# Decoder layer on eight cores: a reordering of small TensorE stages behind the last batch

## What was changed

In the drain, `fold_keys` goes from behind steps B + 4 and B + 5 to behind B + 2 and B + 3, and ScalarE's copy of w_eff from B + 6 to B + 4. The first pair's four key products are spread one to a step over B + 5 to B + 8 (they were two each behind B + 7 and B + 8). Of the second pair's, the first two go from behind B + 10 to behind B + 11, the last step, and the other two from behind B + 11 to behind the second pair's scores; their gelus on ScalarE follow them. In every step, ScalarE's copy of p2T goes ahead of its copies of nmT, oT and x1T.

```diff
-            def gelu(p):
-
-                for ch in range(4):
+            def gelu(p, channels):
+
+                for ch in channels:
                     act.wait_ge(s2["ot_ps"], 4 * p + ch + 1)
...
+                    b = i - 10
+                    if c == 6 and live(b):
+                        act.wait_ge(s1["p2T_ps"], b + 1)
+                        wait(act, s1["x2T_ps"], upto(i - 12))
+                        wait(act, s1["pv2_ps"], b)
+                        copy(p2T[:, :], p2T_ps).then_inc(s1["p2T_ok"], 1)
                     if c == 6:
                         for lag, ps in ((3, "nmT_ps"), (7, "oT_ps"), (9, "x1T_ps")):
...
-                    b = i - 10
-                    if c == 6 and live(b):
-                        act.wait_ge(s1["p2T_ps"], b + 1)
-                        wait(act, s1["x2T_ps"], upto(i - 12))
-                        wait(act, s1["pv2_ps"], b)
-                        copy(p2T[:, :], p2T_ps).then_inc(s1["p2T_ok"], 1)
...
-                if i == B + 6:
+                if i == B + 4:
                     folded_keys()
                 if i == B + 9:
                     nc.scalar.preload_act_table_set("gelu_and_others")
-                    gelu(0)
+                    gelu(0, range(4))
                 if i == B + 11:
-                    gelu(1)
+                    gelu(1, range(2))
...
             scores(0)
             scores(1)
+            gelu(1, range(2, 4))
             nc.scalar.preload_act_table_set("exp_and_others")
...
-            FOLD_AT = {B + 4: [0], B + 5: [1]}
-            OWN_AT = {B + 7: [(0, 0), (0, 1)], B + 8: [(0, 2), (0, 3)], B + 10: [(1, 0), (1, 1)],
-                      B + 11: [(1, 2), (1, 3)]}
+            FOLD_AT = {B + 2: [0], B + 3: [1]}
+            OWN_AT = {B + 5: [(0, 0)], B + 6: [(0, 1)], B + 7: [(0, 2)], B + 8: [(0, 3)], B + 11: [(1, 0), (1, 1)]}
...
             pe.wait_ge(s2["weff_ok"], 1)
-            pe.wait_ge(s2["gel_ok"], 4 * PAIRS)
             pe.wait_ge(kout_in, 16 * JJ)
...
             scores(0)
+            pe.wait_ge(s2["gel_ok"], 4 + 2)
             scores(1)
+            own_products(1, 2)
+            own_products(1, 3)
+            pe.wait_ge(s2["gel_ok"], 4 * PAIRS)
             turn(0)
```

## The program it belongs to

```python
def reference(x, ctx, ...):
    # differential attention: 16 heads, two softmax maps each
    x = _layernorm(x + attn(x))
    # cross attention over 120 context rows
    scores = einsum('bqd,bkd->bqk', x, ctx)
    x = _layernorm(x + einsum('bqk,bkd->bqd', softmax(scores), ctx))
    # ffn: a batch norm over all rows of all 32 batches, then product keys
    mu, var = mean(x, axis=0), mean(square(x - mu), axis=0)
    xn = (x - mu) * rsqrt(var + eps) * gamma + beta
    q = xn @ w_q.T
    sim = einsum('pbnhd,hkpd->pbnhk', q, keys)      # then top 8 of 32, twice, top 8 of their sums
    o = einsum('bnd,bnhkd->bnhk', x, key_in[idx])
    o = gelu(o) * softmax(scores)
    x = _layernorm(x + einsum('bnhk,bnhkd->bnd', o, key_out[idx]))
```

## Where the time went without the edit

| what | value |
|---|---|
| median of 3 runs | 399.68 us (399.09 to 401.99) |
| the profiled execution's own time | 399.26 us |
| its span in the profile, slowest core | 397.1 us |
| spans of the eight cores | 392.5 to 397.1 us |
| PE busy | 328.7 us (83%) |
| DVE busy | 334.6 us (84%) |
| ACT busy | 266.2 us (67%) |
| POOL busy | 205.5 us (52%) |

### One profiled run, no edit

One profiled execution on the slowest core, in us unless ns is written; L12 is line 12 of the kernel. 1 busy time (PEld: TensorE's weight loads), 2 busy tenths in 40 slices (PEclk: granted clock), 3 DMA queues, 4 the chain that ended last, 5 costly groups with the idle time before them and its releaser, 6 DMA issues.

```text
span 397.1 us, 13162 instructions; the slowest of 8 cores (392.5 to 397.1 us)
## 1 busy us (share of the span) xinstructions
PE 328.7 (83%) x4684; PEld 206.0 (52%) x4687; DVE 334.6 (84%) x1123; ACT 266.2 (67%) x761; POOL 205.5 (52%) x593
## 2 busy tenths in 40 slices
PE   8799999999999999999999999999999730024574
PEld 3444555556555555556555555556587510024574
DVE  5178798999999999999999999997455489999795
ACT  3325799899998998899988999889723641003320
POOL 1112145566778668777777767877763210280221
PEclk9699999999999999999999999999966895555658
DMA  2863864557567544654455444420000200000001
GB/s 62 210 133 86 108 137 85 121 115 110 93 121 118 113 88 107 124 123 91 89 122 125 99 96 91 78 54 5 3 2 0 106 1 1 0 2 5 2 3 29
DMA packets 91816, 30.36 MB, mean 76 GB/s; under 512 B 76008, under 2 KB 91368, under 8 KB 91624
## 3 DMA queue, kind: packets, MB, share of 16 engines
q1 hardware_dynamic: 91608, 29.45, 36.9%
q10 hardware_dynamic: 144, 0.07, 0.1%
HBM read 11.94 MB, written 0.26 MB: 31 GB/s over the span
## 4 chain that ended last, share of the span: by engine, by line
PE 56%; DVE 13%; ACT 13%; issue 9%; POOL 5%; DMA 2%; SPq 1%; POOLq 0%; DVEq 0%; ACTq 0%
PE psum L1212 14%; PE psum L1161 9%; ACT qk_parts L559 5%; PE psum L1243 5%; ACT p L613 5%; PE psum L1173 4%; PE psum L1218 3%; DVE nmax L805 3%; PE psum L1274 3%; PE psum L1084 3%; PE psum L1237 2%; PE psum L1330 2%; POOL ylo L268 2%; DMA bias_t<-in_L_attn_b_proj 2%; PE psum L1256 2%
## 5 line engine op out<-in xcount | busy, mean ns | idle before, releaser
L805 DVE TENSOR_REDUCE nmax<-psum 128x4 f32<-128x512 f32 x256 | 171.8, 676 | 9.6 <-PE psum L1212 8.2
L613 ACT ACTIVATE p<-psum 128x512 f32<-128x512 f32 x256 | 148.1, 611 | 15.0 <-PE psum L1218 13.9
L1212 PE MATMUL psum<-k,q 32*128 32x128 bf16 x1024 | 91.6, 215 | 8.2 <-ACT p L613 4.7
L1218 PE MATMUL psum<-q,k 32*128 32x128 bf16 x1024 | 94.0, 216 | 0.6 <-ACT p L613 0.5
L1212 PEld LDWEIGHTS psum<-k,q 32*128 32x128 bf16 x1024 | 55.9, 92 | 70.4 <-issue 35.3
L1161 PE MATMUL psum<-p,vp 128*32 128x256 f32 x1024 | 68.7, 385 | 0.2 <-ACT p L613 0.2
L1218 PEld LDWEIGHTS psum<-q,k 32*128 32x128 bf16 x1024 | 56.0, 92 | 3.6 <-ACT p L613 2.0
L482 POOL TENSOR_TENSOR qk_parts<-qk_rest,qk_parts 128x128 bf16<-128x128 f32 x32 | 14.6, 457 | 68.0 <-ACT qk_parts L559 68.0
L559 ACT ACTIVATE qk_parts<-psum 128x384 bf16<-128x384 f32 x64 | 27.9, 488 | 23.5 <-PE psum L1243 20.1
L1161 PEld LDWEIGHTS psum<-p,vp 128*32 128x32 f32 x1024 | 26.6, 109 | 18.1 <-ACT p L613 0.7
L1243 PE MATMUL psum<-w_qkv,xT_all 128*128 128x384 f32 x64 | 27.5, 512 | 0.0
(11 more groups left out here) (179 smaller groups left out, 734.7 us busy)
## 6 DMA issues: line engine op xcount, KB each, us to landing
xT_all<-in_xT SPq DMA_DIRECT2D x8, 256.0 KB, 3.6
x_all<-in_x SPq DMA_DIRECT2D x8, 256.0 KB, 3.7
cT_all<-in_ctxT SPq DMA_DIRECT2D x8, 240.0 KB, 3.3
c_all<-in_ctx SPq DMA_DIRECT2D x8, 240.0 KB, 3.6
wq_s<-in_L_ffn_w_q SPq DMA_DIRECT2D x16, 64.0 KB, 2.7
iota_t<-const_iota SPq DMA_DIRECT2D x1, 1024.0 KB, 4.5
gel<-in_L_ffn_key_in SPq DMA_DIRECT2D x4, 128.0 KB, 8.0
k<-qk_parts SPq DMA_TRANSPOSE x32, 3.3
```

The source lines that it names most:

```text
L613: nc.scalar.activation(p32[:, k, :], st_bank[k % 2][:, :], ACT.Exp, scale=SCALE).then_inc(s1["exp_ok"], 1)
L805: nc.vector.tensor_reduce(nmax[b % 2][:, MC * k:MC * k + MC], s_bank[k % 2][:, :].rearrange("q (g k) -> q g k", g=MC), AX.X, ALU.max, nega ...
L1212: last_s = mm(s_bank[at % 2][:, cols], q4[scored % DEEP][rows, slot, :], k4[scored % DEEP][rows, slot, :], start=True, stop=True)
L1218: last_st = mm(st_bank[k % 2][:, cols], k4[b % DEEP][rows, slot, :], q4[b % DEEP][rows, slot, :], start=True, stop=True)
```

## A guess before measuring

The drain was taken as bound by TensorE up to about 285 us, then by small steps' round trips between engines. With 8.4 us taken off and 7.2 us added, net 1.2 us less, it predicted 398.4 us (396.0 to 401.0).

## Measured

Run time went down by 0.57%.

The changed kernel takes 397.47 us (median of 20 runs, 395.75 to 398.99) against 400.02 us of the kernel before (20 runs, 397.27 to 401.99). The ratio is 0.9943, with a 95% interval of 0.9926 to 0.996: about 2.3 us less. The profiled execution itself took 396.53 us, with a span of 394.4 us on its slowest core (397.1 before).

A forecast was written before the change was run, and what follows sets the result against it.

The forecast's parts named there:

- ScalarE's new order "counted as nothing": ScalarE's copies: p2T moves ahead by three copies, the others back by one; counted as nothing.
- The folding moved into steps that TensorE fills, 3.8 us more: Drain: folding at full clock in steps that TensorE fills was to add 3.8 us.
- 1.9 us back from the folding behind B + 4: Drain, behind B + 4: taking the folding away was to take off 1.9 us.
- The second folding (3.5 us) replaced by one key product (1.7 us), 1.8 us back: Drain, behind B + 5: 3.5 us of folding taken off, one key product of 1.7 us at low clock added.
- One key product more behind B + 6, 1.7 us: Drain, behind B + 6: one added key product was to cost 1.7 us at the low clock.
- Half the block behind B + 7, 1.7 us back: Drain, behind B + 7: taking half the block of key products away was to take off 1.7 us.
- Half the block behind B + 8, nothing: Drain, behind B + 8: nothing counted, since half a block at low clock costs what the whole did at full.
- 1.3 us at the end, from the last x_pass and its turn: Behind B + 10: only 1.3 us off, not 3.5; last x_pass ended at 313.90 us, its turn ran at 315.22.
- The products behind the last step and behind the scores: End of drain: products hide under the statistics, 3.9 us from last turn to scores; last two under the top-8 choice.
- The way to a slower kernel: Drain: folding costs full 3.8 us, about half of 8.4 returns, scores at lower clock: 402 us; slower by over 1%: 0.07.

## Review

### Why the prediction came out near the time, and where its steps were off

The prediction was 398.4 us (396.0 to 401.0), a net 1.2 us less; measured were 397.47 us, about 2.3 us less. The direction and the range held. (Taken from the 399.68 us of the three runs before, 1.2 us less is 398.5; the tenth does not matter.) The reasons held in part, and that the time came near is partly luck: the largest effect was left out and nearly cancels itself.

Lengths of steps below are intervals from one xstats instruction (VectorE's statistics of x2T, one per step) to the next, as medians of the eight cores in one profiled execution: 21 repeating steps from the first to the 22nd, then ten steps of the drain. "At B + 6" is the interval that ends in step B + 6 and holds what stands behind step B + 5.

**The main cause of the outcome.** Three amounts make it up.

1. Copying p2T first saves 2.4 us in the 21 repeating steps (169.6 to 167.2 us). VectorE was busy in 142 of 150 us there, and its only idle time was a wait of 0.43 us per step for that copy before its statistics. With p2T first and VectorE made to wait for the last copy instead, the gain was gone (170.3 us).
2. The same order costs time in the drain, because the x1T copy, for which the next cross scores wait, stands behind p2T, and some of the key products then ran at the low clock. Between profiled executions it is 2.5 to 2.7 us. With p2T first only up to step B + 1 the kernel took 396.05 us against 397.47 of the changed kernel, so by timed medians it is 1.4 us.
3. The rearranged foldings and key products save about 1.7 us in the drain between profiled executions. Alone they took 398.94 us against 400.11, ratio 0.997 (0.9942 to 0.9997), so 1.2 us by timed medians.

With the 2.4 us of the traces for the repeating steps and the timed amounts for the drain this is −2.4 + 1.4 − 1.2 = −2.2 us, against −2.3 measured. With the copy order alone the two opposite effects cancelled: 399.96 us against 400.11, ratio 0.9989 (0.9961 to 1.0017). With both gains and without the cost in the drain (p2T first only up to step B + 1) the ratio was 0.9883 (0.9847 to 0.9919).

**The step that failed: ScalarE's new order "counted as nothing".** It is the largest single effect of the diff, twice, and zero only in the sum. The copies' own lengths gave no hint; who waits for each did. The group of the x2T statistics in the profile of before says so:

```profile
L876 DVE BATCH_NORM_STATS2 xstats<-psum 128x6 f32<-128x128 f32 x32 | 9.5, 297 | 16.2 <-ACT p2T L559 14.4
```

That is 14.4 us of idle time of a nearly full engine behind one copy. It is a sign and not a price: the 9 us of it in the 21 repeating steps became 2.4 us of time, since VectorE then waited for TensorE at another place.

**The folding moved into steps that TensorE fills, 3.8 us more: right.** The two intervals grew by 1.84 us each in the changed kernel, 3.7 us together, and by 1.71 us each with the rearranged drain alone. The folding ran at full clock on every core, in 1.88 us.

**1.9 us back from the folding behind B + 4: missed.** Its interval went from 4.40 to 4.57 us with the rearranged drain alone. Taking the block out gave nothing, so it had not been what set the length of that step.

**The second folding (3.5 us) replaced by one key product (1.7 us), 1.8 us back: only at the low clock.** The interval at B + 6 fell by 1.52 us in the median. But in the profile of before the second folding had met the low clock on most cores (3.47 us, with intervals of 5.8 to 6.2 us); on the core where it took 2.23 us the interval was 4.79 us, and against that the exchange gave 0.3 us. With only the second pair's products moved, and so nothing there, the interval fell by 1.16 us, because this folding ran faster.

**One key product more behind B + 6, 1.7 us: right on half of the cores.** In the changed kernel the interval at B + 7 went from 3.3 to between 4.7 and 4.8 us on the four cores where the product ran at the low clock (1.93 us). On the other four (1.04 us), and with the rearranged drain alone on all eight, it went to 3.0 to 3.2 us: at full clock the product did not lengthen the step.

**Half the block behind B + 7, 1.7 us back: right**, 4.84 to 3.17 us. **Half the block behind B + 8, nothing: missed in size**, 3.16 to 2.46 us with the rearranged drain alone, for the remaining product ran in 1.03 us at full clock, while the prediction had priced it at the low one.

**1.3 us at the end, from the last x_pass and its turn: right where it was read.** On the slowest core, from which the prediction took its rows, and on the two others where the block ahead of the turn had run at the low clock, the last interval was 3.3 or 3.4 us and is 2.15 us now, 1.2 us less. In the median of the cores it fell by 0.77 us, since on others that block had run partly or wholly at full clock. The turn now waits for x_pass and for no product. With only the second pair's products moved the kernel took 398.94 us, as much as with the whole rearranged drain alone.

The interval at B + 10, for which nothing was predicted, fell by 0.49 us with the rearranged drain alone; why is not shown.

In sum, the rearranged drain alone gives −1.7 us in its ten steps and −1.2 us in the timed runs, against the −1.2 us predicted. The missed terms are of both signs and nearly cancel, which is luck too. The products behind the last step and behind the scores are hidden, as was said: from the last turn to the scores it took 3.88 us before and 3.90 after. The way to a slower kernel, with half the saving lost and the scores at the low clock, did not come: the scores ran at full clock in 3.67 us before and after, so what the low clock would have cost them, about 1 us by the prediction, stays untested.

What stays open is how far single profiles can be trusted here: the pieces read from one profiled execution of the changed kernel sum to −0.9 us, and the 20 timed runs say −2.3 (−3.0 to −1.6). With the drain's pieces taken from timed runs the sum closes, but each of them carries about 1 us of doubt itself.

### What to carry to other kernels

The order of small copies on one engine is a schedule for all the engines that wait on them. Before it is moved, look for who waits for each copy, in the repeating steps and again in the drain: here the same order was worth −2.4 us in one and between +1.4 and +2.7 us in the other, and choosing it per stage took 4 us off where the uniform change took 2.3. Idle time behind one copy tells where to look and not what is to be had: of 0.43 us per step, 0.12 came back. A block that is taken out of a step gives its length back only if the step was bound by it: of two blocks of 1.9 and 3.5 us behind neighbouring steps, one gave nothing, and the other, replaced by a shorter one, 1.5 in the median and 0.3 on the core where it had run faster. Before such a block is priced from one core's profile, compare the cores and a second run.

### What the runs showed of the hardware

TensorE's granted clock in the drain differs among the cores of one execution of the same program: in the kernel before, the second folding took 3.47 us on core 6 and 2.23 us on core 7. Beside the places of the blocks this moves the ten steps by more than a microsecond (44.9 to 46.4 us) while the 21 steps before them agree within 0.25 us. Moving the foldings ahead and splitting the key products went with a higher clock: from 285 to 316 us the eight cores were granted 0.72 to 0.80 of full speed in the kernel before, 0.78 to 0.89 in the changed kernel and 0.80 to 0.90 with the rearranged drain alone. But not at every moment: between 290 and 300 us three cores of the changed kernel (0, 1 and 4) stood at about the low level (0.51, 0.51 and 0.50), below the same cores before (0.58, 0.55 and 0.68), and between 300 and 305 us all eight were granted 0.80 to 1.00, against 0.50 to 0.79 before. In these 5 us the slowest core of the kernel before was at 0.50 of full speed, the 1.2 GHz level:

```profile
300.00:305.00 5.00, 4.68 (x15) 3.50 (x15) 2.95 (x13) 1.46 (x6) 1.78 (x6) 0.50 0.00 0
```

and that of the changed kernel, less busy there, full speed, the 2.4 GHz level:

```profile
300.00:305.00 5.00, 3.94 (x22) 3.12 (x22) 3.60 (x16) 1.30 (x7) 2.38 (x8) 1.00 0.00 0
```

The columns are the stretch, its length, then busy time and instructions of PE, PEld, DVE, ACT and POOL, the granted clock, and DMA. The busy time of PE is shorter partly because of the clock, and why the full clock came back earlier in the changed kernel is not explained by these runs.
